# Output projection rows two tiles ahead, and half of the feed-forward weights split in the first feed-forward chunk

**Trace summary.** How to read it: one execution, slowest core, us unless ns; L and a number is a source line. 1 busy time by engine, 2 the same in 40 slices (tenths; PEclk the granted TensorE clock), 3 DMA queues, 4 the chain that set the end, 5 groups by cost and what they waited for, 6 DMA issues and landing times. The chain is left out here.

```text
span 4213.8 us, 88830 instructions
## 1 busy us (share of the span) xinstructions
PE 4026.4 (96%) x35668; PEld 3260.8 (77%) x35732; DVE 2813.4 (67%) x3675; ACT 2381.1 (57%) x3410; POOL 2376.4 (56%) x987
## 2 busy tenths in 40 slices
PE   6996999999999999999999988999999999999967
PEld 4885888888888788878888766888888888888843
DVE  5664888888888888888888764434344344554436
ACT  3554888888888788888888742223323211311113
POOL 1114999999999899999999602222222011121106
PEclk9998999999999999999999999999999999999978
DMA  5888999999999899998998672001001200210032
GB/s 204 296 287 303 336 343 324 348 333 334 340 333 344 303 332 334 338 337 312 326 336 324 220 252 69 20 21 41 20 21 50 78 21 21 100 38 30 11 114 80
DMA packets 296593, 871.70 MB, mean 207 GB/s; under 512 B 37732, under 2 KB 120676, under 8 KB 227748
## 3 DMA queue, kind: packets, MB, share of 16 engines
q1 hardware_dynamic: 283236, 845.74, 57.0%
q10 hardware_dynamic: 11952, 19.93, 1.4%
q0 software_dynamic: 1168, 3.02, 0.2%
HBM read 759.54 MB, written 109.05 MB: 206 GB/s over the span
## 5 line engine op out<-in xcount | busy, mean ns | idle before, releaser
L640 POOL TENSOR_TENSOR scores<-scores,mask 128x2048 f32<-128x2048 f32 (+1 forms) x512 | 1961.0, 3875 | 125.9 <-DMA scores<-in_fside_Bx16xSxS 125.5
L741 DVE CUSTOM_DVE_ANT_0 scores<-ps_s,scores 128x2048 f32<-128x2048 f32 x512 | 1173.3, 2292 | 243.6 <-PE ps_s L655 145.7
L665 PE MATMUL ps_t<-ident,scores 128*128 128x128 f32 x8192 | 1095.5, 277 | 0.7 <-DVE probsT L748 0.7
L665 PEld LDWEIGHTS ps_t<-ident,scores 128*128 128x128 f32 x8192 | 921.9, 141 | 168.4 <-ACT probsT L775 62.5
L767 ACT ACTIVATE scores<-scores,neg_top 128x2048 f32<-128x2048 f32 x512 | 1027.0, 2006 | 37.3 <-DVE neg_top L741 27.8
L1263 ACT ACTIVATE act_out<-up,b 128x512 f32<-128x512 f32 x256 | 176.0, 688 | 976.8 <-PE up L127 976.6
L655 PE MATMUL ps_s<-keys,queries 96*128 96x512 f32 x2048 | 624.5, 425 | 48.6 <-DVE neg_top L741 18.4
L748 DVE COPY probsT<-ps_t 128x512 f32<-128x512 f32 x1024 | 660.5, 686 | 7.2 <-PE ps_t L665 7.1
L775 ACT ACTIVATE probsT<-ps_t 128x512 f32<-128x512 f32 x1024 | 551.9, 589 | 33.0 <-PE ps_t L665 21.2
L700 PE MATMUL ps_pv<-probsT,values 128*32 128x128 f32 x16384 | 556.0, 276 | 1.1 <-DVE probsT L748 0.9
L700 PEld LDWEIGHTS ps_pv<-probsT,values 128*32 128x32 f32 x16384 | 418.6, 109 | 87.7 <-issue 87.3
(11 more groups left out here) (311 smaller groups left out, 5086.1 us busy)
## 6 DMA issues: line engine op xcount, KB each, us to landing
scores<-in_fside_Bx16xSxS SPq DMA_DIRECT2D x512, 1024.0 KB, 7.3
mask<-scratch_mask SPq DMA_DIRECT2D x128, 512.0 KB, 7.9
queries<-scratch_q SPq DMA_DIRECT2D x384, 64.0 KB, 3.4
keys<-scratch_k SPq DMA_DIRECT2D x96, 256.0 KB, 7.3
scratch_q<-parts SPq DMA_DIRECT2D x64, 256.0 KB, 4.5
scratch_k<-parts SPq DMA_DIRECT2D x64, 256.0 KB, 3.0
scratch_mask<-mask_rows SPq DMA_DIRECT2D x32, 512.0 KB, 5.0
xin<-in_x SPq DMA_DIRECT2D x8, 1024.0 KB, 7.1
```

The source lines that it names most:

```text
L640: pool.tensor_tensor(part, part, mask[:, it % 2, 0:pool_cols(n)], ALU.add).then_inc(masked.sem, 1)
L665: last = pe.transpose(ps_t[:, bank, i * P:(i + 1) * P], scores[:, slot, kt * P:(kt + 1) * P], ident[:])
L741: dve.tensor_tensor_reduce(out=part, in0=ps_s[:], in1=part, scale=-1.0, scalar=-LOW, op0=ALU.add, op1=ALU.min, accum_out=neg_top[:, n % HG ...
```

**Starting point.**

| | us |
|---|---|
| median of 3 runs | 4214.85 (4208.83 to 4218.61) |
| profiled execution | 4215.78 |
| its span | 4213.8 |
| PE busy | 4026.4 (96%) |
| DVE busy | 2813.4 (67%) |
| ACT busy | 2381.1 (57%) |
| POOL busy | 2376.4 (56%) |

**Task.**

```python
x = layer0(x):   # attention block, D = 512, 16 heads
    q, k, v from ln(src) * (1 + scale) + shift
    probs = softmax(where(mask, -inf, q k^T / sqrt(32) + bias))
    x  = x + (concat(probs v) @ Wo + bo)           # output projection
    h  = ln(x) * g2 + beta2
    x  = x + (gelu2(h @ W1 + b1) @ W2 + b2)        # first feed-forward, 512 -> 2048 -> 512
x = layer1(x):   # expert feed-forward: weights Wi, Wo chosen per batch, layer norm after it
x = layer2(x):   # uses gram_schmidt(U), gram_schmidt(V) (32 columns each)
x = layer3(x):   # domain adapter and layer norm
```

**Patch.** Rows are loaded two tiles ahead instead of three, while the context stays three ahead. The output projection loads and splits only the first half of W1 and W2 (8 pieces, one every three tiles). The other half is loaded and split by the mechanism of the experts' weights, in four pieces of 128x2048 in tiles 0 to 7 of the first feed-forward chunk, and TensorE waits for those pieces from tile 8 on.

```diff
--- before.py
+++ after.py
@@ -808,15 +808,16 @@
     QF = 4
     NQ = FT // QF
     CTX, ROWS, SPREAD, OUT = 3, 6, 4, 4
-    LEAD = 3
+    LEAD, ROW_LEAD = 3, 2
     HALVES = 2
+    AHEAD_Q = NQ // 2
     ctx_v = s["ctx"].rearrange("u p (g m) -> u p g m", m=P)
     x0_v = s["x0"].rearrange("(u p) c -> u p c", p=P)
     x1_v = s["x1"].rearrange("(u p) c -> u p c", p=P)
     first_v = s["x1"].rearrange("(n t p) c -> n p t c", p=P, t=TPC)[0]
     hn, gain, beta = ahead["hn"], ahead["gain"], ahead["beta"]
-    n_pieces = 2 * NQ * HALVES
-    tile_of = [j * 3 // 2 for j in range(n_pieces)]
+    n_pieces = 2 * AHEAD_Q * HALVES
+    tile_of = [j * 3 for j in range(n_pieces)]
     LN_AT = tile_of[-1] + 2
     assert LN_AT + 3 + TPC <= n_tiles
     with Kit(nc) as k:
@@ -903,7 +904,8 @@
                         load_first()
                     if u + LEAD < n_tiles:
                         load_ctx(u + LEAD)
-                        load_rows(u + LEAD)
+                    if LEAD <= u + ROW_LEAD < n_tiles:
+                        load_rows(u + ROW_LEAD)
                     if u >= 2:
                         store(u - 2)
                 store(n_tiles - 2)
@@ -1032,6 +1034,8 @@
     A_BUFS = 3
     steps = ortho["R"] // n_first
     spacing = FT // steps
+    AHEAD_Q = NQ // 2
+    LATE = 2 * (NQ - AHEAD_Q)
     E = d["L1_cond_Wi"].shape[0]
     assert steps * n_first == ortho["R"] and spacing >= 4
     names = {"w1": ("L0_cond_W1", "L1_cond_Wi"), "w2": ("L0_cond_W2", "L1_cond_Wo"), "b1": ("L0_cond_b1", "L1_cond_bi"),
@@ -1082,16 +1086,21 @@
         y_last = k.sem("n_y_last")
         gs_sq, gs_root, gs_inv = k.count("n_gs_sq"), k.count("n_gs_root"), k.count("n_gs_inv")
 
+        def piece_at(ph, q, i):
+            return 2 * (q - AHEAD_Q) + i if ph == 0 else LATE + (ph - 1) * 2 * NQ + 2 * q + i
+
         def pieces(n, f):
-
+            if n == 0 and f < 2 * LATE:
+                q, i = AHEAD_Q + f // 4, f // 2 % 2
+                yield "load" if f % 2 == 0 else "split", 0, q, i, piece_at(0, q, i)
             for v, ph in zip(starts[1:], range(1, len(starts))):
                 g = (n - (v - 1)) * FT + f
                 for q in range(NQ):
                     for i in range(2):
                         if g == 4 * q + 5 + 2 * i:
-                            yield "split", ph, q, i, (ph - 1) * 2 * NQ + 2 * q + i
+                            yield "split", ph, q, i, piece_at(ph, q, i)
                         if g == 4 * q + 4 + 2 * i:
-                            yield "load", ph, q, i, (ph - 1) * 2 * NQ + 2 * q + i
+                            yield "load", ph, q, i, piece_at(ph, q, i)
 
         def part_of(q, i, side):
             if i == 0:
@@ -1196,8 +1205,8 @@
 
                 def rise(n, f):
                     i = n * FT + f
-                    if n in starts[1:] and f % QF == 0:
-                        pe.wait_ge(w_lo.sem, w_lo.at((phase(n) - 1) * 2 * NQ + 2 * (f // QF)))
+                    if f % QF == 0 and (n in starts[1:] or n == 0 and f >= AHEAD_Q * QF):
+                        pe.wait_ge(w_lo.sem, w_lo.at(piece_at(phase(n), f // QF, 0)))
                     if i >= 2:
                         pe.wait_ge(act_ready.sem, act_ready.at(i - 2))
                     for c in range(KT):
@@ -1210,8 +1219,8 @@
                     pe.wait_ge(split.sem, split.at(i))
                     if f == 0 and n >= 1:
                         pe.wait_ge(taken.sem, taken.at(n * TPC - 1))
-                    if n in starts[1:] and f % QF == 0:
-                        pe.wait_ge(w_lo.sem, w_lo.at((phase(n) - 1) * 2 * NQ + 2 * (f // QF) + 1))
+                    if f % QF == 0 and (n in starts[1:] or n == 0 and f >= AHEAD_Q * QF):
+                        pe.wait_ge(w_lo.sem, w_lo.at(piece_at(phase(n), f // QF, 1)))
                     for t in range(TPC):
                         last = mm3(pe, out[:, t, :], (a[i % A_BUFS][0][:, t * P:(t + 1) * P], a[i % A_BUFS][1][:, t * P:(t + 1) * P]),
                                    (w2[0][:, f, :], w2[1][:, f, :]), f == 0, f == FT - 1)
@@ -1270,9 +1279,9 @@
                                               raw_view(to, q, j, e[to])).then_inc(raw_in.sem, 16)
                             else:
                                 act.wait_ge(raw_in.sem, raw_in.at(piece))
-                                if j == 1:
+                                if j == 1 and to > 0:
                                     act.wait_ge(down_done.sem, down_done.at((starts[to] - 1) * (FT - 1) + min(4 * q + 3, FT - 2)))
-                                    if q == NQ - 1:
+                                    if q == NQ - 1 and to > 0:
                                         act.wait_ge(tile_done.sem, tile_done.at(starts[to] * TPC - 1))
                                 act.activation(part_of(q, j, 0), hn[:].rearrange("p t c -> p (t c)").rearrange("p (c n) -> p c n", c=KT),
                                                ACT.Copy).then_inc(w_hi.sem, 1)
```

**After the run.** Faster: a run takes 0.54% less time than it did.

The changed kernel takes 4189.63 us (median of 5, 4188.23 to 4196.08) where the kernel before takes 4213.16 us (median of 5): a ratio of 0.9946, 95% interval 0.9933 to 0.9959.

What follows compares the result with a forecast made beforehand. The prediction held that waits, mostly from SyncE's queue order, and not TensorE bound the output projection. 15 us won there less 4 us lost in the first feed-forward chunk gave net 11 us: 4204 us, range 4193 to 4213.

Steps and rivals of the forecast that it cites:

- What bounds the stage: Output projection: TensorE isn't the bound; an undisturbed tile takes 3.25 us against 4.24 us each, 28.6 us lost to waits.
- Where the loss sits: Output projection: most of 28.6 us put down to SyncE's queue, where row loads wait 64.3 us for the previous step's store.
- How much comes back: Output projection: a little over half of 28.6 us, 15 us; first layer norm, its row loads and busy DMA engines stay.
- The cost in the feed-forward: First feed-forward chunk: four double-size pieces' splits put off activations and the next Gram-Schmidt step, 4 us of TensorE idle.
- the wait that the forecast named: First feed-forward chunk: TensorE idles for activations put off by splits in two in-order queues, put at 4 us.
- The rival that made it slower: First chunk: ScalarE stands for piece loads and Gram-Schmidt; TensorE loses 25 us, projection gives 12, 4228 us; slower 0.04.

**Why the prediction was wrong.**

The forecast was a gain of 11 us: 15 us won in the output projection and 4 lost in the feed-forward.

**The main cause of the 23.5 us.** The output projection was held by the order of waits in SyncE's one in-order queue, which delayed the context loads and, through VectorE's normalised tile, TensorE. There were two such waits: the row load's, for the store issued one step before (64.3 us of the queue's time), and the weight load's, for a free half of the raw buffer. The change takes most of the first (64.3 to 15.0 us) and all of the second at once: a lead of two lets the store be a step older, and a piece every three tiles instead of every one and a half finds its half of the buffer free. 29 of the stage's 32 tiles (the 29 tiles) fell from 122.87 to 100.43 us. With one row buffer fewer in the changed kernel, so that the store is again only one step old, the first wait was back at 61.8 us and they took 112.18 us. With all 16 weight pieces left in the stage and only the two places in the queue mended (rows two ahead, the weight load behind its step's other loads and the store), they took 104.27 us and the kernel 4197.09 against 4215.33 us. So 18.6 of the 22.4 us come back without a byte or a split less. In the changed kernel itself, what the moved weights give by the wait that falls away and what by their bytes and split steps isn't separated by any run. With the rows alone two ahead, SyncE issued nothing for 4.6 us between a store and the weight load that waited, and the context load came behind it. The Trainium skill, in DMA: Bandwidth & Descriptors, section "Anatomy of one DMA — SWDGE (gpsimd) path", says for DMAs that GpSimd issues that "any semaphore wait happens on the issuing sequencer before dispatch"; the 4.6 us agree with it for the queue of SyncE.

**What bounds the stage: right.** The forecast was that TensorE isn't the bound but waits, and that 122.87 - 29 x 3.25 = 28.6 us could at most be won, at a tile pace of 3.25 us. The pace after the change is 3.46 us a tile, and an undisturbed one still takes 3.24 us.

**Where the loss sits: half right.** The forecast put most of the loss down to the row load's wait for a store. With the rows two ahead and nothing else changed that wait fell from 64.3 to 12.5 us, yet the kernel gained only 7.3 us (4206.23 against 4213.54), because the queue then stood 37.1 us at the weight load, where it had stood 10.7 us. The trace of the kernel before shows that 10.7 us too, and the forecast passed over it: a wait that looked small behind a larger one in the same queue was the next to hold it.

**How much comes back: the step that failed.** The forecast kept nearly half of the 28.6 us back, for the first layer norm, the loads of its rows and busy DMA engines, and so counted 15 us. What stayed was 100.43 - 29 x 3.24 = 6.5 us, and 22.4 us came back. In the kernel before the DMA engines weren't at their limit: with all pieces in the stage and the queue mended they moved 293 GB/s against 244. The forecast also called the whole 28.6 us waits. It is a difference of paces and holds slower matmuls too: of the 22.44 us, 15.67 are idle time of TensorE and 6.77 are busy time. That the idle part alone is close to the 15 is chance. Part of the busy time is the clock. In the kernel before, TensorE idled 5.61 us at one tile and the twelve matmuls behind it ran at a granted clock of 0.50, the lower of its two levels (1.2 instead of 2.4 GHz), and took 5.29 us where those of the next tile took 2.88, which is 2.4 of the 6.77 us. The granted clock over the 29 tiles was 0.96, and is 1.00 after.

**The cost in the feed-forward: oversized.** The forecast charged 4 us of TensorE's idle time for the four pieces split in chunk 0 of the feed-forward. Chunk 0, from its first activation to that of chunk 1, took 97.01, 97.31 and 97.80 us in the three kernels without the moved pieces and 98.00, 96.99 and 98.74 us in the three with them, half a microsecond more in the mean, which is within their scatter. The splits took their 1.91 us on ScalarE and 2.29 us on VectorE, as forecast, but TensorE's wait for activations in the changed kernel's chunk 0 was 3.7 us where it had been 3.8 us. ScalarE's Gram-Schmidt square roots, which the forecast saw put off, came 20.8, 21.0 and 20.1 us apart in the changed kernel instead of 20.5, 20.5 and 20.1. In the other two kernels with the moved pieces some were put off, up to 24.4 and 25.1 us apart, and TensorE waited 5.1 and 5.4 us for activations there, against 3.5 to 4.4 us in the three kernels without the pieces. So the wait that the forecast named appears in two of three kernels, at 1 to 2 us.

**The rival that made it slower.** The forecast's strongest way to a slower kernel was that TensorE loses 25 us in chunk 0 while ScalarE stands for the pieces' loads and the Gram-Schmidt steps. Chunk 0 grew by 0.99 us.

**What to carry to other kernels.**

Where loads and stores share one in-order queue, list every wait of that queue with the age of what it waits for. Here the wait for a store issued a step ago took 2.6 us each time in the mean (64.3 us in 25), and what stood behind it paid. Mend all of them before judging one: here two edits worth 7 to 8 us each gave 23.5 us together. The rows two ahead, with the load that must wait issued last in its step, gave 18.2 us without moving any work.

**What else the runs showed.**

Behind the load of the first bias, 8 KB as columns of four-byte elements, the queue's next issue is slow: this context load's issue takes 6.1 to 7.1 us in each of the six kernels, where the median in the kernel before is 0.43 us. No run took that load out or changed its form, so that it is the cause is argued from its place and not shown. In the kernel before, SyncE in order of time shows it at the load of `b`, and the context load behind it needs 6.22 us to be issued:

```profile
2464.17 0.46 SPq L894 DMA_DIRECT2D b<-in_L_cond_b  x1
2464.67 6.22 SPq L869 DMA_DIRECT2D ctx_in<-scratch_ctx  x1
```

In the changed kernel:

```profile
2447.27 0.59 SPq L895 DMA_DIRECT2D b<-in_L_cond_b  x1
2447.91 6.53 SPq L870 DMA_DIRECT2D ctx_in<-scratch_ctx  x1
```

What it costs goes with how far the queue is ahead: TensorE ran out of work 4.8 us after the bias load's issue in the kernel before, and 14.4 us after it in the changed kernel. TensorE in order of time in the kernel before:

```profile
2474.57 0.79 PE L125 MATMUL out_o<-pair_hi,cT0hi 128*128 128x512 f32 x1 [5.61 <-DVE cT0lo L982]
2475.16 0.63 PE L126 MATMUL out_o<-pair_lo,cT0hi 128*128 128x512 f32 x1
```

And in the changed kernel:

```profile
2458.15 0.50 PE L125 MATMUL out_o<-pair_hi,cT0hi 128*128 128x512 f32 x1 [0.39 <-DVE cT0lo L984]
...
2464.19 0.49 PE L125 MATMUL out_o<-pair_hi,cT1hi 128*128 128x512 f32 x1 [2.53 <-DVE cT1lo L984]
```

The same hold-up cost TensorE 5.61 us of idling, and a tile at half the clock behind it, in one kernel, and at most 2.9 us in the other, where the granted clock stayed at 1.00. That is 5.1 of the 22.4 us that the 29 tiles gained: 2.7 of idling and 2.4 of slow matmuls. The stretch of that tile in the kernel before, with a granted clock of 0.50:

```profile
2474.50:2480.00 5.50, 5.43 (x13) 4.16 (x14) 3.04 (x5) 1.66 (x3) 0.00 (x0) 0.50 0.90 320
```
